# A DLRM tower kernel: seven products of a chunk in one run, transposes one chunk later, Gram products two chunks later

## The edit

In each chunk TensorE does its seven products in one run, then the two turns of the chunk before, then the Gram banks of the chunk two before, then both halves of a finish step, which starts one chunk later. ScalarE's order follows: finish copies, copies of the turns of the chunk before, the copy of this chunk's `ps_h`, Gram copies of two chunks before. Behind the last chunk come `turn_x(LAST)`, the Gram of the chunk before the last, and then, as before, `turn_h(LAST)` and the last Gram. The second half of the batch is finished as before.

```diff
--- before.py
+++ after.py
@@ -352,14 +352,18 @@
             for c in range(CHUNKS):
                 for t in range(TILES):
                     sum_product(c, t)
-                    if t == 1 and c > 0:
-                        turn_h(c - 1)
-                    if t == 2:
-                        turn_x(c)
-                    if t in (3, 4) and c > 0:
-                        gram(c - 1, t - 3)
-                    if t >= 5 and GROUP_CHUNKS[0] < c < LAST:
-                        finish_first(c - GROUP_CHUNKS[0] - 1, t)
+                if c > 0:
+                    turn_h(c - 1)
+                    turn_x(c - 1)
+                if c > 1:
+                    for k in range(BANKS[c - 2]):
+                        gram(c - 2, k)
+                if GROUP_CHUNKS[0] + 1 < c:
+                    for t in (5, 6):
+                        finish_first(c - GROUP_CHUNKS[0] - 2, t)
+            turn_x(LAST)
+            for k in range(BANKS[LAST - 1]):
+                gram(LAST - 1, k)
             turn_h(LAST)
             for k in range(BANKS[LAST]):
                 gram(LAST, k)
@@ -458,16 +462,19 @@
             act.dma_start(bias2[:], b2_in).then_inc(top_loaded, 16)
             act.wait_ge(zeros_made, 1)
             for c in range(CHUNKS):
+                if GROUP_CHUNKS[0] + 1 < c:
+                    finish_first(c - GROUP_CHUNKS[0] - 2)
                 if c > 0:
-                    copy_h(c - 1)
                     copy_hx(c - 1)
-                if GROUP_CHUNKS[0] < c < LAST:
-                    finish_first(c - GROUP_CHUNKS[0] - 1)
-                copy_x(c)
-                if c > 0:
-                    for k in range(BANKS[c - 1]):
-                        copy_gram(c - 1, k)
-            copy_h(LAST)
+                    copy_x(c - 1)
+                copy_h(c)
+                if c > 1:
+                    for k in range(BANKS[c - 2]):
+                        copy_gram(c - 2, k)
+            finish_first(CHUNKS - GROUP_CHUNKS[0] - 2)
+            copy_x(LAST)
+            for k in range(BANKS[LAST - 1]):
+                copy_gram(LAST - 1, k)
             copy_hx(LAST)
             for k in range(BANKS[LAST]):
                 copy_gram(LAST, k)
```

## What the kernel has to compute

```python
e = jnp.stack([tbl_f[ids[:, f]] for f in range(39)], axis=1)   # 512 x 39 x 32
def _cin_layer(h0, h, W):                                      # F0 = 39
    Wr = W.reshape(F0, Fi, K)
    return jnp.einsum('bid,bjd,ijk->bkd', h0, h, Wr)
conv1 = _cin_layer(e, e, W1)                                   # K = 128
hidden1, final1 = conv1[:, :64, :], conv1[:, 64:, :]
conv2 = _cin_layer(e, hidden1, W2)                             # K = 128
z = jnp.sum(jnp.concatenate([final1, conv2], axis=1), axis=2)
h = jnp.concatenate([z, dense_ctx], axis=1)
h = jnp.maximum(h @ W_top1 + b_top1, 0.0)                      # 512
h = jnp.maximum(h @ W_top2 + b_top2, 0.0)                      # 256
y = h @ W_top3
```

## Where the time went without the edit

| what | value |
|---|---|
| median of 3 runs | 322.02 us (318.96 to 322.66) |
| profiled execution, its own time | 324.75 us |
| its span | 322.6 us |
| mean granted TensorE clock | 0.899 |
| TensorE matmul (PE) busy | 253.1 us, 78% |
| GpSimd (POOL) busy | 200.9 us, 62% |
| ScalarE (ACT) busy | 157.6 us, 49% |
| VectorE (DVE) busy | 148.5 us, 46% |

### Profiler output for the unedited kernel

The page is one execution under the profiler, slowest core; times in us unless marked ns, Lnnn a source line. Parts: engine busy times, 40 slices in busy tenths (PEclk is TensorE's granted clock), DMA queues, the critical chain, the costliest instruction groups (busy, mean ns, idle before and its releaser), DMA issues.

```text
span 322.6 us, 3578 instructions
## 1 busy us (share of the span) xinstructions
PE 253.1 (78%) x1227; PEld 121.7 (38%) x1227; DVE 148.5 (46%) x164; ACT 157.6 (49%) x340; POOL 200.9 (62%) x176
## 2 busy tenths in 40 slices
PE   0006297995996995995787789999999999965996
PEld 0002032441341441441333335555444454444965
DVE  2917165365366266256266367347347347300011
ACT  0000335673763673772836726438368558784001
POOL 4778788788778788788787778878778600000000
PEclk9999878696996798796979959999999999997899
DMA  7646657657657746756657756765855854100000
GB/s 246 222 131 166 171 161 210 188 142 211 184 149 207 205 135 197 220 141 176 178 156 205 210 156 175 230 168 138 231 155 157 253 170 112 40 2 0 0 2 0
DMA packets 27279, 49.98 MB, mean 155 GB/s; under 512 B 5984, under 2 KB 14432, under 8 KB 27134
## 3 DMA queue, kind: packets, MB, share of 16 engines
q1 hardware_dynamic: 20282, 43.58, 44.2%
q0 software_dynamic: 5504, 2.61, 6.3%
q10 hardware_dynamic: 1476, 3.57, 3.2%
HBM read 44.56 MB, written 5.15 MB: 154 GB/s over the span
## 4 chain that ended last, share of the span: by engine, by line
POOL 40%; PE 37%; issue 11%; DMA 6%; ACT 4%; SPq 1%; DVE 1%; POOLq 0%
POOL xg L244 40%; PE ps_h L255 13%; PE ps_f L292 6%; PE ps_g L285 5%; PE ps_f L301 3%; DMA ops<-spill 2%; DMA xg<-table_in,idx 2%; PE ps_t L265 2%; DMA spill<-xg 1%; PE ps_f L316 1%; PE ps_x L273 1%; PE ps_f L310 1%; PE ps_f L309 1%; ACT gram_g L410 1%; ACT gram_x L412 1%
## 5 line engine op out<-in xcount | busy, mean ns | idle before, releaser
L244 POOL DMA_INDIRECT xg<-table_in,idx x172 | 200.7, 1167 | 55.9 <-issue 52.1
L490 DVE TENSOR_TENSOR z<-ops 117x768 f32<-117x768 f32 (+1 forms) x154 | 134.7, 931 | 128.1 <-DMA ops<-spill 125.1
L255 PE MATMUL ps_h<-z,w_pair 117*64 117x384 f32 (+1 forms) x616 | 140.6, 556 | 59.8 <-DVE z L490 59.7
L255 PEld LDWEIGHTS ps_h<-z,w_pair 117*64 117x64 f32 x616 | 35.9, 148 | 112.3 <-DVE z L490 57.4
L285 PE MATMUL ps_g<-xdiag,hx 128*103 128x156 f32 x256 | 47.9, 327 | 0.4 <-ACT hx L397 0.4
L285 PEld LDWEIGHTS ps_g<-xdiag,hx 128*103 128x103 f32 x256 | 36.2, 180 | 28.0 <-issue 27.4
L397 ACT COPY hx<-ps_t 128x384 f32<-128x384 f32 (+1 forms) x22 | 10.4, 473 | 72.4 <-PE ps_t L265 72.4
L405 ACT COPY xdiag<-ps_x 32x234 f32<-32x234 f32 (+1 forms) x88 | 30.0, 341 | 0.8
L410 ACT COPY gram_g<-ps_g 64x240 f32<-64x240 f32 (+1 forms) x43 | 24.5, 569 | 9.9 <-PE ps_g L285 8.0
L412 ACT COPY gram_x<-ps_g 39x240 f32<-39x240 f32 (+1 forms) x43 | 24.3, 565 | 0.5
L413 ACT COPY gram_x<-ps_g 39x228 f32<-39x228 f32 (+1 forms) x43 | 23.4, 545 | 0.5
(11 more groups left out here) (59 smaller groups left out, 74.2 us busy)
## 6 DMA issues: line engine op xcount, KB each, us to landing
ops<-spill SPq DMA_DIRECT2D x105, 351.0 KB
spill<-xg SPq DMA_DIRECT2D x42, 117.0 KB
xg<-table_in,idx POOLq DMA_INDIRECT x172, 4.3
w_c<-w_c_in ACTq DMA_DIRECT2D x1, 1280.0 KB, 7.3
w_t<-w_t_in ACTq DMA_DIRECT2D x2, 512.0 KB
w_f<-w_f_in ACTq DMA_DIRECT2D x1, 640.0 KB, 9.0
ops<-spill SPq DMA_DIRECT2D x5, 117.0 KB
w_pq<-w_pairs_in ACTq DMA_DIRECT2D x1, 204.8 KB
```

The source lines that it names most:

```text
L244: gp.indirect_dma_start(out=xg[:, c % XG_SLOTS, n * D:(n + 1) * D], out_offset=None, in_=table, in_offset=bass.IndirectOffsetOnAxis(ap=idx ...
L255: mm = pe.matmul(ps_h[s * J:(s + 1) * J, c % 2, 0:half], w_pair[:, t, :], z[:, (TILES * c + t) % Z_SLOTS, s * half:(s + 1) * half], start= ...
L490: dv.tensor_tensor(z[:, k % Z_SLOTS, 0:COLS[c]], ops[:, c % 2, a, 0:COLS[c]], ops[:, c % 2, b, 0:COLS[c]], ALU.mult).then_inc(z_made, 1)
```

## Measured

Change in run time: +2.0%.

The changed kernel takes 327.6 us in the median (325.59 to 329.63) against 321.63 us before: a ratio of 1.0199, 95% interval 1.0108 to 1.0289. Timed a second time, beside other runs of the kernel before, it took 327.44 us against 321.92: 1.0217 (1.0133 to 1.0301). It is slower, clear of noise, by about 2% or some 5.5 to 6 us; whether by more or by less than 2% the intervals leave open. A ratio is estimated with its interval from the undisturbed executions alone, so it is not exactly the quotient of the medians beside it, which take in the few slower ones.

The account below looks back on a forecast made before the run. Data were taken to pace the kernel up to the last gather, then TensorE; ScalarE's copies behind chunk 20 (+2.5 us) and 1 us allowed made about 3.5 us on 322.02: 325.5 us, 319.5 to 331.5 in 8 cases of 10.

Parts of the forecast that it names:

- main term: Ahead of the closing products: the added lag moves ScalarE copies behind the last data, +2.5 us.
- step 2: Start of the closing products: ScalarE's last copy ends at about 297.5 us against 294.98 before, +2.5 us.
- Step 1: Behind chunk 20's products, from about 273.8 us: ScalarE's copies in a listed order, ending at about 297.5 us.
- step 3: TensorE up to 2.5 us behind its data at chunk 20, and idling longer before the closing products: 1 us together.
- Step 4: TensorE's products in one run: fewer switches, under 1 us a chunk of 12, helping if the end hung on TensorE.

## Afterwards

### Why the prediction was right

Forecast were 325.5 us (319.5 to 331.5) and a kernel that is a little slower; 327.6 us was measured, 2.0% above before. The mechanism was the forecast one; the size of its main term was not, and that the sum came near is in part luck (step 2).

**The main cause.** The added lag (transposes one chunk later, Gram products two chunks later) moves ScalarE's work behind the last data. With this lag alone, and the seven products not in one run, the kernel took 329.97 us against 321.92 before. The closing matrix products need every Gram copy, and no chunk's products can be summed before VectorE has made its last `z` (the product of two operands that TensorE reads). From the last `z` of chunk 20 to the closing products pass 17.4 us in one trace of the kernel before (span 318.5 us) and 22.0 us in the other (span 322.6 us), and 24.5 us in both traces of the changed kernel: 2.5 to 7.0 us more, which brackets the 5.5 us between the medians (327.44 and 321.92). Against the trace with 17.4 us, ScalarE's work in the stretch grows from 31 instructions and 13.6 us to 49 and 20.9 us: the eight Gram copies of chunk 18 (4.5 us) and the copies of chunk 19's turns (2.1 us) are most of it, as those now stand behind chunk 20's products. With eight Gram copies of 0.55 us left out of the changed kernel (4.4 us of ScalarE's work) it took 322.6 us instead of 327.4: ScalarE's queue is what ends last there.

**Step 1, the order of work behind chunk 20.** The prediction listed ScalarE's copies one by one from about 273.8 us and put the last of them at 297.5 us. In the trace it ended at 297.15 us, and the products of chunk 20 ended at 273.67. The order held, and the end is 0.35 us off, but two errors offset each other. The last Gram copy of chunk 20 ended at 293.7 us, 1.3 us ahead of the forecast's 295.0: the copies of the transposes of chunks 19 and 20 took 2.1 and 2.0 us instead of 2.4 and 2.7, and began sooner, while a copy that was not listed (`y_sb`) took 0.39 us. The work of chunk 21 behind it took 3.4 us instead of 2.5; its Gram products alone took 1.36 us, against 0.78 us in the trace of before.

**Step 2, the size against before.** Here the term was mis-sized: +2.5 us for the extra copies, on the closing products' start at 295.03 us in the trace of before. That trace was of an execution above the median (324.75 us against 322), in which TensorE was granted a clock of 0.68 from 180 to 192 us and ended chunk 20's products some 10 us behind VectorE. The traces of the changed kernel are of its fastest execution in each timing (325.59 and 326.54 us); the first traces of the two kernels differ by 0.9 us in span, where the medians differ by 5.5 to 6. In a second trace of the same kernel the clock there was 1.00, the sum of chunk 19 was copied 3.8 us before the last `z` of chunk 20 instead of 1.8 us behind it, and the closing products started at 291.60 us. Against that the term is 7.0 us (24.45 - 17.44). The medians are 5.5 us apart, between 2.5 and 7.0. Of the second trace of each kernel the difference in span closes: 7.0 us in this stretch, -1.0 us as the last `z` came earlier in the changed kernel (273.14 against 274.16), 0.1 us in the closing products, together 6.1 us, which is 324.6 - 318.5. The forecast time came out near because the median of before, 322.0 us, was taken as its base though the difference was taken from a trace with a slower end, and because 1 us was added for step 3; the missing 2 us lay within the range.

Both traces of before have stretches at half clock, in which a product of four records takes 1.55 us instead of 0.87. The last one ahead of 200 us begins behind waits of TensorE for `z`: 2.1 and 0.9 us from 182 us on in the first trace, 3.0 and 1.0 us from 168 us on in the second. It ends while TensorE works without a gap. The Trainium skill, "TensorE: Matmul & The Clock Gate", Part 1: The HAM clock gate, says of the clock that "the default state is throttled, and activity releases the throttle". The two traces agree with it. What differs is where this last stretch lies. In the second trace TensorE still waited for data behind it, so its cost was absorbed. In the first it lay just ahead of the time in which TensorE has no gap: the same work took 10.5 us instead of 6.8, TensorE was 4.5 us later at its end (196.8 against 192.3 us), and it was still 4.5 us later when ScalarE copied the sum of chunk 19 (274.9 against 270.3 us).

**Step 3, 1 us for TensorE's lag and for the clock.** Mostly not needed. TensorE ended chunk 20's products 0.9 us behind the last `z`, and the closing products took 26.3 and 27.0 us in the traces of the changed kernel, 27.6 and 26.9 in those of before. The mean granted clock is lower after the change (0.868 to 0.890 against 0.894 to 0.930), and one piece of that was seen in the chain behind the last data: chunk 21's Gram products, for which ScalarE waits, took 1.36 and 1.37 us after the change, 0.78 and 1.22 us before. What the lower clock costs elsewhere was not measured; the last `z` of chunk 20 came no later than before (272.74 and 273.14 us against 273.05 and 274.16).

**Step 4, what the run spares.** It was estimated at under 1 us of TensorE's time a chunk, and as no help where the end doesn't hang on TensorE. The estimate held: TensorE was busy 12.6 us less over 22 chunks (240.5 against 253.1), some 0.6 us a chunk. Where the lag is absent the run does help. With the run alone, and ScalarE's copy of the sum ahead of the Gram copies, the kernel took 318.74 us against 321.84 before: 3.1 us spared, by the run and that order together, in four executions. With the lag alone it took 329.97 us, with lag and run 327.44; these 2.5 us are not clear of noise. So the lag costs about 8 us (8.1 without the run, 8.7 with it), and the run gives back some 3.

**What a run needs.** The run without lag is good only if ScalarE's order fits. With the copy of a chunk's sum left behind the eight Gram copies, the kernel took 346.46 us: TensorE waited 65.2 us in all for that copy. Moved ahead of them, the wait was 0.6 us and the time 27.7 us less (318.74 us). The Trainium skill, "PSUM — Partial Sum Buffer", Engine vs sequencer instructions, calls ScalarE's queue strictly first in, first out; by that rule a copy can't pass the ones ahead of it, and the trace agrees: the sum's copy at 286.75 us follows the eighth Gram copy, and TensorE's turn begins 0.05 us behind its end.

**Left open.** How often the half-clock stretch of the kernel before lies where it is carried to the end, and so which of the two traces of it (closing products 17.4 or 22.0 us behind the last `z`) is nearer to the usual one. What each part of the lag costs alone (the transpose of the gathered rows, the Gram products, the finish steps): only Gram copies were taken out by themselves.

### What to carry to other kernels

A deeper software pipeline can hide waits in the middle, but each added stage is drained once behind the last data: count which engine drains it, copy by copy, before counting what the middle saves. Where the middle is paced by data, only the drain is felt. Before a difference is taken from one trace, look whether that execution's own time is the median's; the base here was 3.4 us late at the very point from which the difference was taken. And when an engine's products are gathered into a run, move the copy that frees its next step to the head of the copying engine's queue.

### What was not expected of the hardware

Two executions of the same program had a granted TensorE clock of 0.68 and 1.00 in the same stretch (180 to 192 us). TensorE came out of it 4.5 us later in the one than in the other, and it was still 4.5 us later some 80 us on. TensorE is busy without a gap from 192 us on (12.00 of 12 us in each window up to 276 us, in both), so the later one had no time in which to catch up. A like stretch at half clock 12 us earlier, in the other execution, cost nothing in the end, as TensorE waited for data behind it.
